# Where VectorE rotates the next queries, and when the key stack's last copies are issued

### Which function is being tuned?

```python
def _apply_rope(x):                      # on the normalised x (q side) and on ctx (k side)
    return x * cos_ri + _rotate_half(x) * sin_ri

q, k = _apply_rope(q), _apply_rope(k)
Q = split_heads(q @ Wq_w.T + Wq_b); K = split_heads(k @ Wk_w.T + Wk_b); V = split_heads(v @ Wv_w.T + Wv_b)
attn = softmax(einsum('bhqd,bhkd->bhqk', Q, K) / sqrt(8))
att_out = merge_heads(attn @ V) @ Wo_w.T + Wo_b

x = x + tanh(g_xattn[0]) * att_out       # "the sum of the attention result"
x = x + tanh(g_ffn[0]) * moe(layernorm(x))   # rms norm, router, top 2 of 8, silu experts, + skip
```

### What was edited?

`rotate_q(c + 2)`, which stands at the end of VectorE's second pass of a chunk, moves up to stand right behind the last maximum of that pass, ahead of `add_attention(b - 1)` and `statistics1(b - 1)`. On SyncE, `stack_k_low(c + 1)`, which issues the last three of the six key copies, moves from the second pass of a chunk to the first, right behind `stack_k_high(c + 1)`. Nothing is computed otherwise.

```diff
@@ SyncE, for b in range(B) @@
                 if u == 0 and there(c + 1):
                     stack_q_low(c + 1)
                     stack_k_high(c + 1)
-                if u == 1 and there(c + 1):
                     stack_k_low(c + 1)
@@ VectorE, for b in range(B + 2 * CH) @@
                 if real(b + 2):
                     maximum(b + 2, 3)
+                if u == 1 and there(c + 2):
+                    rotate_q(c + 2)
                 if u == 3 and there(c + 3):
                     widen(c + 3)
                 if real(b - 1):
                     add_attention(b - 1)
...
                 if u == 0 and there(c - 1):
                     statistics2(c - 1)
-                if u == 1 and there(c + 2):
-                    rotate_q(c + 2)
```

### Where does the old version spend its time?

One profiled execution on the slowest core, in us unless ns is written; L12 is line 12 of the kernel. 1 busy time (PEld: TensorE's weight loads), 2 busy tenths in 40 slices (PEclk: granted clock), 3 DMA queues, 4 the chain that ended last, 5 costly groups with the idle time before them and its releaser, 6 DMA issues.

```text
span 502.6 us, 13346 instructions
## 1 busy us (share of the span) xinstructions
PE 406.9 (81%) x3788; PEld 272.7 (54%) x3789; DVE 312.7 (62%) x1112; ACT 258.7 (51%) x578; POOL 248.5 (49%) x205
## 2 busy tenths in 40 slices
PE   6568788987978869869898730899999999999960
PEld 2234445553644645535464420687887778778750
DVE  6376777888787796877778342355555555555430
ACT  3232567675774756738676540455455555544520
POOL 4364214034553551543534476165665666667664
PEclk9777899988897898879888855899999999999996
DMA  6331414055365621411401112243333433434230
GB/s 177 94 96 38 139 34 127 27 134 152 89 183 169 163 87 30 117 51 50 139 25 46 56 59 92 67 66 53 55 54 52 56 55 54 53 52 59 25 26 4
DMA packets 57412, 38.99 MB, mean 78 GB/s; under 512 B 8819, under 2 KB 55030, under 8 KB 57366
## 3 DMA queue, kind: packets, MB, share of 16 engines
q1 hardware_dynamic: 42614, 28.24, 20.9%
q0 software_dynamic: 12736, 8.64, 12.1%
q10 hardware_dynamic: 2016, 1.52, 1.1%
HBM read 14.29 MB, written 11.75 MB: 52 GB/s over the span
## 4 chain that ended last, share of the span: by engine, by line
PE 43%; DVE 19%; DMA 14%; issue 11%; ACT 6%; POOL 2%; POOLq 2%; ACTq 1%; DVEq 0%; SPq 0%
DMA out<-ys,yi 13%; DVE nmx L770 5%; PE bank L1177 5%; PE bank L1374 4%; PE bank L1352 4%; PE bank L1354 4%; ACT pt L543 3%; PE bank L1121 3%; PE bank L1210 2%; PE bank L1364 2%; DVE qb L752 2%; PE bank L1122 2%; PE bank L1164 2%; PE bank L1151 2%; PE bank L1194 2%
## 5 line engine op out<-in xcount | busy, mean ns | idle before, releaser
L482 POOL DMA_INDIRECT out<-ys,yi x72 | 112.3, 1560 | 74.1 <-issue 37.1
L402 POOL DMA_INDIRECT slots_dram<-xr,slu x64 | 63.4, 991 | 87.1 <-ACT pt L543 68.5
L770 DVE TENSOR_REDUCE nmx<-bank 128x4 f32<-128x512 f32 x128 | 85.6, 676 | 8.3 <-PE bank L1151 8.2
L543 ACT ACTIVATE pt<-bank 128x512 f32<-128x512 f32 x128 | 72.5, 595 | 13.5 <-PE bank L1164 12.9
L1057 DVE TENSOR_TENSOR hh<-sg,bank 128x352 f32<-128x352 f32 x72 | 37.5, 521 | 54.5 <-PE bank L1354 45.2
L1374 PEld LDWEIGHTS bank<-wf_sb,hT 128*128 128x128 f32 (+1 forms) x432 | 56.9, 191 | 23.6 <-issue 19.7
L1374 PE MATMUL bank<-wf_sb,hT 128*128 (+1 forms) x432 | 60.8, 277 | 4.4 <-DVE hT L1067 4.4
L689 ACT ACTIVATE ys<-bank,yc 128x128 f32<-128x128 f32 x72 | 26.4, 367 | 63.7 <-PE bank L1374 57.2
L1177 PE MATMUL bank<-pt,v 128*9 128x128 f32 x1024 | 52.7, 291 | 4.0 <-ACT pt L543 2.8
L1352 PE MATMUL bank<-wf_sb,xT 128*128 x144 | 55.8, 470 | 0.0
L1354 PE MATMUL bank<-wf_sb,xT 128*128 x144 | 55.0, 464 | 0.0
(11 more groups left out here) (163 smaller groups left out, 737.7 us busy)
## 6 DMA issues: line engine op xcount, KB each, us to landing
qs<-parts SPq DMA_DIRECT2D x48, 128.0 KB
ks<-parts SPq DMA_DIRECT2D x42, 128.0 KB
xs<-slots_dram SPq DMA_DIRECT2D x72, 66.0 KB, 1.8
wf_sb<-in_wup SPq DMA_DIRECT2D x8, 352.0 KB
x_sb<-in_x SPq DMA_DIRECT2D x8, 256.0 KB, 3.8
ctx_sb<-in_ctx_in SPq DMA_DIRECT2D x8, 256.0 KB, 4.2
out<-x_sb SPq DMA_DIRECT2D x8, 256.0 KB, 2.8
out<-ys,yi POOLq DMA_INDIRECT x72, 3.3
```

The source lines that it names most:

```text
L402: nc.gpsimd.indirect_dma_start(out=slots_dram, out_offset=bass.IndirectOffsetOnAxis(ap=slu[:, c % 2, k, kk:kk + 1], axis=0), in_=xr[:, c % ...
L482: nc.gpsimd.indirect_dma_start(out=out.rearrange("b s d -> (b s) d"), out_offset=bass.IndirectOffsetOnAxis(ap=yi[:, r:r + 1], axis=0), in_ ...
L543: nc.scalar.activation(pt[:, 4 * g:4 * g + 4, :], STB[g % 2][:, :].rearrange("p (h s) -> p h s", h=4), ACT.Exp, scale=SCORE_SCALE).then_in ...
L770: nc.vector.tensor_reduce(nmx[:, b % 2, at:at + 4], SB[g % 2][:, :].rearrange("p (h s) -> p h s", h=4), AX.X, ALU.max, negate=True).then_i ...
```

### What were the times without the change?

| | us |
|---|---|
| time, median of 3 | 509.13 |
| lowest, highest | 508.27, 512.52 |
| time of the profiled execution | 504.38 |
| its span | 502.6 |
| PE busy | 406.9 (81%) |
| DVE busy | 312.7 (62%) |
| ACT busy | 258.7 (51%) |
| POOL busy | 248.5 (49%) |

### Faster or slower?

Run time went down by 4.3%.

| | before | after |
|---|---|---|
| median, us | 508.70 (507.19 to 512.52) | 488.21 (487.06 to 488.99) |
| time of the profiled execution, us | 504.38 | 488.46 |
| its span, us | 502.6 | 486.7 |
| mean granted TensorE clock | 0.885 | 0.907 |

The ratio of after to before is 0.957, with a 95% interval of 0.953 to 0.962.

What follows compares the result with a forecast made beforehand. TensorE's in-order list was taken to bound the attention loop, stopping once a chunk; about 4.5 us back in each of four later chunks makes 18 us, 509.1 - 18 = 491 us, 8 in 10 between 483 and 508.

Steps and rivals of the forecast that it cites:

- The wait for qb: TensorE's idle stop before the q projection, 2.77 us in the chunk shown; about 2.8 us back in each later chunk.
- The later chunks: The four later chunks that rotate: wait, stack wait and slow matmuls, less the late sum, about 4.5 us each, 18 us.
- The two early chunks: No indirect store holds GpSimd back there; it begins when VectorE would be between its two products: 0 to 3 us gained.
- The late sum: The sum into x slips from 182.2 to 183.1 behind the moved rotation, costing at most 0.4 us.
- The clock: TensorE's matmuls after the wait for qb run at the lower clock: some 1.5 us back in each of four later chunks.
- the key copies: TensorE's wait for them goes as they are issued about 4 us earlier: 0.7 to 1 us in each later chunk.
- alone would be worth nothing: Removing the wait for the key copies by itself gains nothing where qb ends later.
- The way to the other side: Stores shut VectorE out, its second product and the sum wait: about 1 us lost per chunk, 514 us; slower by over 1% 0.10.

### Why the prediction came out right, and where its terms were off

**Main cause: VectorE's rotation and GpSimd's collided.** The q rotation is two products on VectorE, qa and qb, 0.68 us each when alone; the k rotation is two products on GpSimd, ka and kb. Before, VectorE's two began behind the sum, beside two indirect stores and ka and kb on GpSimd. In the four later chunks they were over only after both GpSimd products: qa took 3.60 us in three of them, and qb 3.21 us in the other. TensorE, whose list stops there once a chunk, waited 2.0 to 2.8 us for qb and then ran the first two matmuls of the q projection at about half pace in three of the four (2.07 or 2.08 us, after the change 1.02). This is shown, not only argued: with both orders left alone and only GpSimd's rotation made to wait for VectorE's, the kernel took 495.5 us against 508.3 for the kernel before on the same chip (ratio 0.972, interval 0.965 to 0.978), about two thirds of the whole gain, and qa was back at 0.68 us. The Trainium skill states a rule in "SBUF — State Buffer", section "SBUF: two separate sides": a VectorE instruction with two SBUF inputs and a GpSimd instruction that reads SBUF contend for a shared pair of ports, an exclusive lock; the one that starts first keeps it for its whole length, and the other is fully blocked. The trace agrees on the block, but not on who goes first: by the rows qa had started 0.55 us before ka, and still came out behind both GpSimd products.

**The sum of the prediction.** It said 18 us, 491 us in all; measured were 488.2, and 0.957 of before. Its terms, one by one:

- The wait for qb, counted as 2.8 us in each of the four later chunks, goes: right, the trace has no such wait after. But 2.8 us was the longest. The four were 2.4, 2.7, 2.8 and 2.0 us, 9.9 us and not 11.2.
- The later chunks give back 4.5 us each: right in size (its own terms add up to 4.6 to 4.9). Measured by the starts of the transpose of the row maxima on either side of the stop, the four gave 3.3, 4.7, 4.8 and 4.0 us (for the third, 183.55 to 195.51 us before against 173.16 to 180.31 after, so 11.96 against 7.15).
- The two early chunks give 0 to 3 us: by the same measure 0.9 and 0.8 us. Counted from one transpose earlier, though, the first lost 0.3 us and the second gave 0.7, near the low end. In the first the rotation ran free, but SyncE issued six key copies ahead of the maxima, and TensorE waited 2.3 us for those; in the second GpSimd's product got in between VectorE's two, as forecast.
- The late sum costs at most 0.4 us a chunk: about right on the mean, not as a bound. The transpose right behind the rotation waited for the sum not at all in two later chunks, 0.56 us in the other two, and 1.3 us in the second early one, where qb was held.
- The clock: some 1.5 us a chunk for matmuls at the lower clock, 6 us. **That much is not shown.** With TensorE's idle time before the q projection filled by matmuls that compute nothing used, two matmuls of it went from 2.08 to 1.13 us, as that term says, but the time only to 0.997 of before, with an interval that reaches from 3.3 us gained to none. Two stretches of the loop became 2.8 and 2.9 us shorter, one stayed, and one became 2.4 us longer, at a granted clock of 0.86 where it was 0.95. In the whole change the mean granted clock did rise: from the q projection of the second early chunk to the last one it was 0.88 before (88.6 to 221.2 us) and 0.96 after (86.8 to 203.2 us).

**The term that was sized too simply is the key copies.** The prediction gave TensorE's wait for them 0.7 to 1 us in each later chunk, as the trace before has it (0.71, 0.75, 0.73 and 1.53 us), and had no term of its own for the early ones. With the collision gone TensorE comes to that wait at other times: over the loop it was 8.8 us when only the rotation was moved and 7.6 us when only the collision was removed, against 6.3 before, one profile each. Most of the growth is in the second early chunk (1.10 us before, 2.85 and 2.44 then), and behind the wait the q projection was slow in several chunks. By the times: the earlier copies alone gave a ratio of 0.998, nothing. The rotation alone gave 0.968 (0.959 to 0.978), from four executions that spread from 490 to 500 us. Both gave 0.957 (0.953 to 0.962). With the collision removed by GpSimd's wait, the copies took the ratio from 0.972 to 0.963, about 4.4 us, with intervals that just touch. So it is likely, and not shown beyond the noise, that the copies are worth more in company than alone. That they "alone would be worth nothing" was right.

**The way to the other side did not occur.** The fear was that the indirect stores would shut VectorE out and push the second product behind GpSimd's. In all four later chunks VectorE got both products through (0.67 us each), and it was the store behind them that waited: 1.25 to 1.38 us where it takes 0.96 undisturbed.

**Why the profiles differ by less than the times.** The spans differ by 15.9 us, the medians by 20.5. Of the 4.6 us between, some 3.6 is one gap on VectorE in the last chunk that six of the seven profiles of this kernel and its variants have (2.8 to 4.4 us) and the profile before has not. The timeline after, VectorE, 278 to 284 us: TensorE's last matmul ahead of it ended at 280.4.

```profile
279.62 0.19 DVE L868 TENSOR_TENSOR mb<-m 128x32 bf16<-128x32 f32 x1
283.39 0.19 DVE L872 TENSOR_TENSOR tp<-bank,con 128x32 f32<-128x32 f32 x1 [3.57 <-remote]
```

The profiled execution before took 504.38 us, less than any of the 19 timed runs beside the experiments (506.42 at least), so those probably had the gap too. What makes it was not tried and stays open.

**What stays open.** Whether the place ahead of the sum is worth anything by itself: GpSimd held back plus early copies gives 0.963 (0.960 to 0.966), the change gives 0.957 (0.953 to 0.962). And how much the rotation alone gives: its four executions reach from about 8 to about 18 us gained.

### What carries over to other kernels?

When an elementwise instruction with two SBUF inputs shows a duration of several times its usual one, look at what GpSimd ran beside it before you look for its own fault, and separate the two in time, by order or by one wait; here a wait on the engine that had slack gave about two thirds of the gain. A wait that ends just before another one hides its own price: measured alone, removing it gave nothing here (0.998), and with the later one gone it seemed worth some 4 us, so try such pairs together. And a copy that is issued sooner on a shared queue goes ahead of something: here TensorE waited 2.3 us for the maxima behind six key copies, in one chunk.

### What did the runs show of the hardware that was not expected?

- In what follows qa and qb are VectorE's products, ka and kb GpSimd's. The instruction whose row begins first does not always go first. Before, qa began at 182.77 us, 0.55 us ahead of ka and 0.44 us into an indirect store of GpSimd that the two products followed at once, and ended behind kb. A chunk where qa began 0.27 us into such a store had qa through in 0.67 us and qb held for 3.21. After the change qa began 0.60 us into a store that no product followed (171.48 against 170.88) and took 0.67. So a store alone did not hold it; what decides the turn when a store and products follow each other was not tried. The timeline before, 182 to 183 us (the store into which qa began) and 112 to 122 us:

```profile
182.33 0.96 POOL L402 DMA_INDIRECT slots_dram<-xr,slu  x1 [0.30 <-issue]
```

```profile
115.95 1.00 POOL L402 DMA_INDIRECT slots_dram<-xr,slu  x1 [0.30 <-issue]
...
116.22 0.67 DVE L752 TENSOR_TENSOR qa<-xTs,con 128x512 f32<-128x512 f32 x1
...
116.81 3.21 DVE L752 TENSOR_TENSOR qb<-xTs,con 128x512 f32<-128x512 f32 x1
116.97 1.28 POOL L373 TENSOR_TENSOR ka<-cTs,con 128x512 f32<-128x512 f32 x1
...
118.20 1.26 POOL L373 TENSOR_TENSOR kb<-cTs,con 128x512 f32<-128x512 f32 x1
```

- The order of turns is not fixed. In this chunk, as in the three later ones, VectorE came out behind both GpSimd products. In the chunks without stores the two took turns: at 83 to 87 us after the change qa, ka (1.40 us), qb (1.76 us) and kb (1.72 us) came one after the other.
- It holds the other way too: an indirect store that GpSimd began 0.15 us after qb took 1.38 us, 0.96 us undisturbed, and one that began 0.31 us after qb took 1.25. The same section of the Trainium skill's "SBUF — State Buffer" tells of GpSimd being locked out of the ports while it writes the descriptors of its DMAs, there for VectorE in its two-port modes; here it was a float32 product of two SBUF inputs.
